# Scan output with channels on the partitions: head pairs in the two 64-column halves, decayed C from DMA rows, skip and gate moved to the second half

**Profile.** One profiled execution on the slowest core, in us unless ns is written; L12 is line 12 of the kernel. 1 busy time (PEld: TensorE's weight loads), 2 busy tenths in 40 slices (PEclk: granted clock), 3 DMA queues, 4 the chain that ended last, 5 costly groups with the idle time before them and its releaser, 6 DMA issues. The chain is left out here.

```text
span 3100.8 us, 54184 instructions
## 1 busy us (share of the span) xinstructions
PE 3018.5 (97%) x18908; PEld 2608.5 (84%) x18908; DVE 2214.0 (71%) x4141; ACT 1725.9 (56%) x3519; POOL 300.3 (10%) x260
## 2 busy tenths in 40 slices
PE   8999999999999999999679999999999999999999
PEld 7888888888888888888458988988988988988988
DVE  6999999999999999999675555545545545545544
ACT  5888788887888878878622332322323323323323
POOL 0111111111111111111000000000000000000000
PEclk8999999999999999999789999999999999999999
DMA  3122212212212221221510110110110110110110
GB/s 112 69 76 96 93 51 96 96 55 89 96 55 89 96 71 73 96 87 56 187 55 31 52 54 30 51 54 30 51 54 28 53 54 27 54 49 33 54 40 15
DMA packets 64913, 201.91 MB, mean 65 GB/s; under 512 B 9600, under 2 KB 11008, under 8 KB 56080
## 3 DMA queue, kind: packets, MB, share of 16 engines
q1 hardware_dynamic: 64800, 200.74, 18.1%
HBM read 149.86 MB, written 50.86 MB: 65 GB/s over the span
## 5 line engine op out<-in xcount | busy, mean ns | idle before, releaser
L1431 PE MATMUL q<-x2T_hi,fc 128*128 128x256 f32 x2048 | 519.0, 287 | 2.3 <-ACT r L1499 1.3
L1432 PE MATMUL q<-x2T_lo,fc 128*128 128x256 f32 x2048 | 508.1, 282 | 0.0
L1443 PE MATMUL q<-proj,r_hi 128*128 128x512 f32 x1024 | 408.6, 399 | 0.0
L1443 PE MATMUL q<-proj,r_lo 128*128 128x512 f32 x1024 | 404.3, 395 | 0.0
L858 DVE SCALAR_TENSOR_TENSOR acc<-raw,cw,acc 128x256 f32<-128x256 f32 x960 | 393.3, 480 | 3.4 <-ACT acc L654 3.4
L109 PE MATMUL ps_x<-xnT_hi,w_hi 128*128 128x256 f32 x1280 | 390.4, 305 | 1.5 <-DVE xnT_lo L802 1.5
L1431 PEld LDWEIGHTS q<-x2T_hi,fc 128*128 128x128 f32 x2048 | 388.3, 190 | 3.0 <-ACT r L1499 1.6
L1432 PEld LDWEIGHTS q<-x2T_lo,fc 128*128 128x128 f32 x2048 | 388.7, 190 | 0.0
L109 PE MATMUL ps_x<-xnT_hi,w_lo 128*128 128x256 f32 x1280 | 362.5, 283 | 0.0
L695 ACT ACTIVATE e_buf<-e_buf,cum 128x128 f32<-128x128 f32 x1024 | 325.6, 393 | 66.2 <-DMA e_buf<-acs_dram 66.2
L109 PE MATMUL ps_x<-xnT_lo,w_hi 128*128 128x256 f32 x1280 | 362.3, 283 | 0.0
(11 more groups left out here) (188 smaller groups left out, 6444.7 us busy)
## 6 DMA issues: line engine op xcount, KB each, us to landing
e_buf<-acs_dram SPq DMA_DIRECT2D x64, 1024.0 KB, 5.8
gated_dram<-y SPq DMA_DIRECT2D x64, 512.0 KB, 2.6
y_in<-gated_dram SPq DMA_DIRECT2D x32, 1024.0 KB, 6.1
x_in<-x_dram SPq DMA_DIRECT2D x32, 512.0 KB, 4.8
x<-x_dram SPq DMA_DIRECT2D x32, 512.0 KB, 3.7
out_dram<-o_buf SPq DMA_DIRECT2D x64, 256.0 KB, 2.0
fc_src<-w_fc_dram SPq DMA_DIRECT2D x4, 1024.0 KB, 7.8
proj_src<-w_proj_dram SPq DMA_DIRECT2D x4, 1024.0 KB, 16.1
```

What stands on the lines that cost most here:

```text
L1431: pe.matmul(dst, w, xnT_hi[:, k, :], start=(k == 0), stop=False)
L1432: pe.matmul(dst, w, xnT_lo[:, k, :], start=False, stop=False)
L1443: ins = pe.matmul(ps_d[c][:, :], t[:, f, c * P:(c + 1) * P], proj[:, f, :], start=(f == 0 and t is r_hi), stop=(f == MF - 1 and t is r_lo))
```

**Old kernel.**

| what | value |
|---|---|
| time, median of 3 runs | 3101.72 us (3100.19 to 3105.39) |
| the profiled execution, its own time | 3102.59 us |
| its span | 3100.8 us |
| PE / weight loads / DVE / ACT busy, whole span | 97% / 84% / 71% / 56% |
| 70 to 1400 us (first program): PE, DVE, ACT busy | 1313.04, 1246.47, 1088.40 of 1330 us |
| 1600 to 3090 us (second program): PE, DVE, ACT busy | 1482.78, 765.07, 475.19 of 1490 us |
| granted clock, both stretches | 1.00 |

**Task.**

```python
def _L0_attn_ref(u, ...):
    zxbcdt = u @ in_proj_w.T                 # z 1024, xBC 1024+256, dt 16
    xBC = silu(conv4(xBC)); dt = softplus(dt_raw + dt_bias); A = -exp(A_log)
    # per chunk of 128 tokens: a = dt * A, A_cs = cumsum(a)
    scores = (C @ B.T) * tril(exp(A_cs_i - A_cs_j)) * dt_j
    y = scores @ x + (C @ state) * exp(A_cs)
    state = state * exp(A_cs[-1]) + B.T @ (x * dt * exp(A_cs[-1] - A_cs))
    y = (y + x * D) * silu(z)
    y = y * rsqrt(mean(y * y) + EPS) * norm_w
    return y @ out_proj_w.T
def _L0_ffn_ref(x, fast_b, w_fc, w_proj, u, v, gate):
    h = bitlinear(x, w_fc) + gate * (x @ v.T @ fast_b.T @ u.T)
    return bitlinear(relu(h) ** 2, w_proj)
x = u + attn(layernorm(u)); x = x + ffn(layernorm(x))
```

**Patch.** The scan's output is now built with channels on the partitions: for each head, the state (64 weight columns) times a decayed C, then x·dt times the masked scores, both into the same 64 rows of a bank, the two heads of a pair in the two halves. The decayed C is made from exp(A_cs) rows that a DMA spreads over the partitions (a second 1 MB broadcast per chunk) and a DVE product with C. z is projected with channels on the partitions, x is taken from the transposes' bank without a copy, and y, z and x are stored as three parts. The second program loads them by four slots, adds the skip and applies the gate on DVE (`gate_y`), splits from there, and forms the mean square by squares on ACT, sums on GpSimd and a product on TensorE; the transposes of y are gone. The warm-up products at the start are removed.

```diff
+                                 ).then_inc(row_stored.sem, 16)
+                    wait(sp, yT_ps, u.back(1), G2)
+                    wait(sp, row_stored, u, 32)
                     for c in range(CH):
-                        wait(sp, intra_ps, u.back(1), (c + 1) * NQ)
+                        if c:
+                            wait(sp, yT_ps, u.back(1), (c + 1) * G2)
                         sp.dma_start(e_buf[:, c].rearrange("p q h i -> p (q h i)"),
-                                     acs_d[u.b, c].rearrange("h i -> (h i)").partition_broadcast(P)
-                                     ).then_inc(bc_loaded[c].sem, 16)
+                                     acs_d[u.b, 0, c].rearrange("h i -> (h i)").partition_broadcast(P)
+                                     ).then_inc(e_loaded[c].sem, 16)
+                        sp.dma_start(c_buf[:, c].rearrange("p h i -> p (h i)"),
+                                     acs_d[u.b, 1, c].rearrange("h i -> (h i)").partition_broadcast(P)
...
+                def heads_out(u, c, g):
+                    wait(pe, yT_copied, u, G2 * c + g - 1)
+                    if c == 0:
+                        wait(pe, st_added, u.back(2), CH * G2)
                     else:
...
-                def off_diagonal(u, c, g):
...
-                    pe.matmul(y_bank(c, 1 + g)[:, :], bcT[:, u.b, 1, c * P:(c + 1) * P],
-                              state[:, u.b, g * 512:(g + 1) * 512], start=True, stop=True
-                              ).then_inc(off_ps.sem, 1)
+                        wait(pe, st_added, u, G2)
+                    wait(pe, c_scaled, u, G2 * c + g + 1)
+                    wait(pe, s_ready, u, G2 * c + g + 1)
+                    wait(pe, xdt_ready, u, G2 * c + g + 1)
+                    for m in range(4):
+                        cols = slice(m * P, (m + 1) * P)
+                        for s in range(2):
+                            h = 8 * g + 2 * m + s
+                            rows = slice(s * HD, (s + 1) * HD)
+                            pe.matmul(ps_y[g][rows, cols], state[:, u.b, h * HD:(h + 1) * HD],
+                                      c_buf[:, c, h, :], start=True, stop=False)
+                        for s in range(2):
+                            h = 8 * g + 2 * m + s
+                            rows = slice(s * HD, (s + 1) * HD)
+                            ins = pe.matmul(ps_y[g][rows, cols], xdt[:, c, h * HD:(h + 1) * HD],
+                                            e_buf[:, c, h // QUAD, h % QUAD, :], start=False, stop=True)
...
-                def intra(u, c, q):
...
-                        hh = q * QUAD + h
-                        o = (hh % 8) * HD
-                        ins = pe.matmul(ps_i[:, o:o + HD], e_buf[:, c, q, h, :],
-                                        xdt[:, hh * HD:(hh + 1) * HD], start=True, stop=True)
-                    ins.then_inc(intra_ps.sem, 1)
...
+                    if more:
+                        project_dt(n)
+                        project_x(n, 0)
+                        project_x(n, 1)
+                        transpose_dt(n)
+                        project_x(n, 2)
+                    heads_out(u, 0, 0)
+                    if more:
+                        project_x(n, 3)
+                    heads_out(u, 0, 1)
+                    new_state(u, 0, 0)
+                    if more:
+                        project_x(n, 4)
+                        cumulate(n)
+                    new_state(u, 0, 1)
+                    if more:
...
+                    heads_out(u, 1, 0)
+                    if more:
+                        project_z(n, 3)
+                    transpose_xn(n.ahead(1), 0)
+                    heads_out(u, 1, 1)
+                    transpose_xn(n.ahead(1), 1)
+                    new_state(u, 1, 0)
...
+                def y_copy(u, c, g):
+                    wait(act, yT_ps, u, G2 * c + g + 1)
+                    wait(act, y_stored, u, 0)
+                    act.activation(yT[:, 4 * g:4 * g + 4, c * P:(c + 1) * P],
+                                   ps_y[g][:, :].rearrange("p (m t) -> p m t", m=4),
+                                   ACT.Copy).then_inc(yT_copied.sem, 1)
...
-                    for q in range(NQ):
-                        decay_exp(u, 0, q)
-                        if more:
-                            raw_copy(n, q)
-                    if more:
+                    decay_exp(u, 0, 0)
+                    decay_exp(u, 0, 1)
+                    if more:
+                        raw_copy(n, 0)
+                    decay_exp(u, 0, 2)
+                    if more:
+                        raw_copy(n, 1)
+                    decay_exp(u, 0, 3)
+                    if more:
+                        softplus(n)
+                        raw_copy(n, 2)
                         silu_x(n, 0)
+                    silu_z(u)
+                    if more:
+                        raw_copy(n, 3)
                         silu_x(n, 1)
+                    y_copy(u, 0, 0)
+                    if more:
                         silu_x(n, 2)
+                    y_copy(u, 0, 1)
+                    if more:
                         raw_copy(n, 4)
-                    silu_z(u)
-                    if more:
                         silu_x(n, 3)
+                        silu_x(n, 4)
+                        exp_cum(n)
                         z_copy(n, 0)
-                        silu_x(n, 4)
                     decay_exp(u, 1, 0)
...
+                def scale_c(u, c, g):
+                    if g == 0:
+                        wait(dve, c_loaded[c], u, 16)
+                        wait(dve, bcT_ready, u, 1)
+                    n = HEADS // G2
+                    rows = c_buf[:, c, g * n:(g + 1) * n, :]
+                    dve.tensor_tensor(rows, rows,
+                                      bcT[:, u.b, 1:2, c * P:(c + 1) * P].to_broadcast([P, n, P]), ALU.mult
+                                      ).then_inc(c_scaled.sem, 1)
...
-                    mask_cb(u, 0)
-                    scale_inputs(u, 0)
+                    mask_cb(u)
+                    scale_x(u, 0, 0)
+                    scale_x(u, 0, 1)
+                    if more:
+                        dt_bias(n)
+                    scale_c(u, 0, 0)
+                    mask(u, 0, 0)
+                    scale_c(u, 0, 1)
                     next_conv(0)
-                    mask(u, 0, 0)
+                    if more:
+                        dt_first(n)
+                    mask(u, 0, 1)
+                    decay_inputs(u, 0)
                     next_conv(1)
-                    from_state(u, 0, 0)
                     next_conv(2)
-                    from_state(u, 0, 1)
+                    if more:
+                        dt_second(n)
                     decay_state(u, 0)
-                    mask(u, 0, 1)
-                    add_intra(u, 0, 0)
+                    add_state(u, 0, 0)
                     next_conv(3)
-                    add_state(u, 0, 0)
-                    if more:
-                        dt_bias(n)
+                    if more:
+                        cum_copy(n)
+                    add_state(u, 0, 1)
                     next_conv(4)
                     if more:
                         keep_history(n)
-                    add_state(u, 0, 1)
-                    add_intra(u, 0, 1)
-                    mask_cb(u, 1)
-                    scale_inputs(u, 1)
-                    if more:
-                        dt_first(n)
+                    scale_c(u, 1, 0)
+                    scale_x(u, 1, 0)
+                    scale_x(u, 1, 1)
+                    mask(u, 1, 0)
                     if more:
                         statistics(n.ahead(1))
...
+                def add_squares(u):
+                    if not u.exists():
+                        return
+                    wait(pool, rms_ps, u.back(1), 1)
+                    wait(pool, sq_ready_y, u, 2)
+                    pool.tensor_tensor(sq_sum[:, :], parts[:, 0, K_X, :], parts[:, 1, K_X, :], ALU.add).then_inc(sq_step.sem, 1)
+                    for i in range(2, SLOTS):
+                        wait(pool, sq_ready_y, u, i + 1)
+                        wait(pool, sq_step, u, i - 1)
+                        pool.tensor_tensor(sq_sum[:, :], sq_sum[:, :], parts[:, i, K_X, :], ALU.add
+                                           ).then_inc(sq_step.sem, 1)
+                    wait(pool, sq_step, u, SLOTS - 1)
+                    pool.tensor_tensor(sq_tok[:, :], sq_sum[:, 0:TOK], sq_sum[:, TOK:2 * TOK], ALU.add
+                                       ).then_inc(sq_step.sem, 1)
...
+                def sum_squares(u):
+                    wait(pe, sq_step, u, SLOTS)
+                    wait(pe, xT_lo_ready, u.back(1), CH)
+                    for c in range(CH):
+                        ins = pe.matmul(ps_t[0][:, c * 32:(c + 1) * 32], sq_tok[:, c * P:(c + 1) * P],
+                                        ones[:, 0:32], start=True, stop=True)
```

(199 more changed lines are left out.)

500 lines of the change are left out of this document (186 added, 314 removed).

**Predicted.** TensorE was taken to set the end before and after in the scan, a DVE and ACT ring to slow the second program. 3102 + 40 (first program) + 290 (second) = about 3430 us, between 3230 and 3610.

**After the run.** Slower: a run takes 18.4% more time than it did.

The kernel with the change takes 3670.77 us (median of 4, 3670.35 to 3671.79) against 3100.95 us before (median of 4, one run more than in the table of the kernel before): a ratio of 1.1835, 95% interval 1.1815 to 1.1856. The profiled execution spans 3668.6 us. Both programs and the preparation between them became longer, by 567.8 us in sum. In the rows PE is TensorE, PEld its weight loads, DVE VectorE, ACT ScalarE, POOL GpSimd and SP the queue that issues transfers; what stands behind `<-` is what an engine waited for.

A forecast was written before the change was run, and what follows sets the result against it.

The forecast's parts named there:

- The main cause: Second program: the new order ties DVE and ACT into a ring for each pair of tile pairs, slower than TensorE's products.
- the second program's term: Second program: 7.3 us a unit, about 9 with gaps between engines and ReLUs in two pieces, or 290 us over 32 units.
- the first program's estimate: Scan: waits give back the about 100 us saved on products and cost 40 us more.
- One turn: Second program: one turn of the DVE and ACT ring takes 6.9 us against 4.3 us of products.
- 26.3 us: Second program: the output projection waits for the fourth low part, three turns and 5.7 us, where the products need 17.1 us.
- the transposes removed: Second program: 16 removed records at 0.118 us return 1.9 us a unit.
- 100 us of product time saved: Scan: TensorE's products fall from 11.3 to 8.2 us a unit, 3.1 us less, about 100 us over 32 units.
- The price of a record: Scan: each of 128 records in alternating 64-column halves costs TensorE 0.064 us, as in the warm-up.
- ACT's order: Scan: the second chunk's exponentials stand behind the last convolution on ACT, so DVE meets it later; part of the waits.
- The way to the other side: Both programs: engines run far enough ahead that TensorE stays the bound, 100 and 60 us saved, 2940 us; faster: chance 0.08.

**Why the direction was right and the size was not.**

The forecast was 3430 us with 3230 to 3610 as range; the kernel took 3670.77 us. The main cause is the one named, at a larger size, and one cause was not seen: an idle time at the first program's loop jump, worth 85 us. Two steps failed, the size of the second program's term and the first program's estimate, each about 110 us too low.

**The main cause: the skip and the gate, moved into the second program, tie DVE (VectorE) and ACT (ScalarE) into a ring, gate - high copy and square of y - ReLU - square - split - low part - split - next gate.** Confirmed. One turn was forecast at 6.9 us and measured at 6.94 us, against 4.3 us of TensorE's products. That the two agree so closely is partly luck: the gate is three passes of 1.6 us in all where 1.4 us stood, and DVE's splits and the low part took 0.2 us less than their summed durations. Putting each gate one pair earlier, with the work unchanged, took 192 us off, and TensorE's wait for ACT in the loop fell from 126.2 us (30 units) to 7.9 us (24 units). The second program as a whole lost 400.4 us.

**The failed step, second program: 9 us a unit, 290 us.** It was 400.4 us; the last unit has no gates behind it, so over 31 units that is about 12.9 us a unit. From the first gate to the output projection it took 27.2 us (2558.59 to 2585.83 us in the trace), where 26.3 us stood in the sum; that was near. Two terms were missing. The ring starts late: the low-rank product ended at 2555.44 us, the first gate began 3.1 us later, behind DVE's low-rank split and output, and TensorE has only 1.4 us of products left for that time. And the idle time costs clock: 0.85 granted in 2503 to 2526 us and 0.79 in 2526 to 2534 us, where 1.00 stood before, so the first half of the projection took 7.3 and 8.4 us in alternate units instead of 5.7. Along the chain that ended last the parts add up: 27.2 us for 17.1 us of products is 10.1, the late start 3.1 - 1.4 = 1.7, the projection's clock 1.6 to 2.7, less 1.4 us for the transposes removed and the sum product added (4 x 0.44 and 0.36 us in the chains): 12.0 to 13.1 us. Counted on TensorE itself, its waits (5.2, 4.2 and 0.5 us a unit) less the same 1.4 us leave about 4 us of the 12.9 for the lower clock; what of this falls inside the ring TensorE would otherwise have waited.

**Breaking the ring did not bring the time back.** DVE's time inside the loop is the second bound: with the gates one pair earlier TensorE still waited 4.1 us a unit for the last low part. It is not DVE's own work alone. In that run the mean cast took 693 ns instead of 423 and the mean skip pass 608 instead of 479, since some of them ran under GpSimd's sums of squares (one such cast took 1.52 us); that is 3.2 us a unit, and no run took the sums away. Taking two gates out of the loop gave 91 us more (3324.5 to 3233.7 us) and left up to 2.9 us of wait a unit; the mean cast fell to 493 ns with it, so the 91 us are not the gates' work alone. Part of the wait stays because the slots are single and the fourth shares its memory with the output buffer: its gate waited up to 1.5 us for the load.

**The failed step, first program: 100 us of product time saved, given back with 40 us on top.** The price of a record was near (0.055 us against 0.064 forecast, 0.118 before), and ACT's order did cost time: with the burst out of the way and the ReLUs of the second chunk set ahead of the last silu, which waits for the last convolution, 68 us came back. The size, 149.8 us instead of 40, was off by a cause that was not in the sum: at every second unit, where TensorE's loop jumps back, it idled 7.1 us, while 3.5 MB of broadcasts, y store and input load filled the DMA engines, and then ran about 5 us at the lower clock. Starting the second chunk's broadcasts, the y store and the input load behind them later took 85 us off. 85 + 68 = 153 us is the first program's loss; without both it ends 3 us ahead of before. The saving of 100 us does not show there all the same: TensorE's waits that are left, 25 us at the jump and 7 us for the scaled x in 600 to 1400 us, are 1.8 us a unit of the 3.1 us forecast as saved; where the rest went was not traced.

The Trainium skill, page "Runtime: NRT & Kernel Launch", section "Instruction fetch mechanics", says that a taken branch whose target is not in the fetched window makes the sequencer fetch the page by DMA before it goes on. The traces agree: at each of nine jumps one 16 KB block of the instruction queue moved in TensorE's idle time, and TensorE started 2.6 to 2.9 us after it, with the burst in place and without. With the burst the block moved 4.7 us after TensorE fell idle (870.33 against 865.63 us), without it right at the jump; that is the difference between 7.1 and 2.5 us. The kernel before moved no block of that queue in 600 to 1400 us, which fits that its jump shows no such idle time; why its loop needed none was not tried. That the block is TensorE's is read from its time alone.

**Preparation of the second program: not in the sum.** It cost 17.6 us; it was not tried apart.

**The way to the other side**, the engines far enough ahead of each other that TensorE stays the bound (2940 us), did not happen in either program. The order of the work kept most of it away, as the lower times of the experiments show; that it is all of it is not shown, since the best of them, 3233.7 us, is still slower than before. Of the 570 us, 436 are traced by runs: 192 + 85 + 68 + 91, within the sum of 3670.8 - 3233.7 = 437. By the traces the remaining 133 us lie in the second program (115 us) and its preparation (18 us), while the first program ends level with before (1505.0 against 1506.1 us). The low part's wait of up to 2.9 us a unit and its clock are in the 115 us; they were not taken apart further.

**What to carry to other kernels.**

Before moving work to engines that look half idle, follow the order of the two engines around one turn: if each waits for the other within a turn, the turn costs the sum of the passes along the ring (6.94 us here, against 4.3 us of products), whatever the engines' busy shares (58% and 48% here). Then add what the new idle time does to the bound engine: where the ring starts, and the clock after each gap. And look at what a burst of transfers meets, a loop's jump included; moving its start by two projections gave 85 us. A third engine counts too: GpSimd's sums made DVE's passes longer.

**What the runs showed of the hardware.**

The idle time of TensorE at its loop's jump was not expected: 7.1 us a time beside 3.5 MB of transfers, 2.5 us without them. It ended 2.6 to 2.9 us after a 16 KB instruction block in both cases; full DMA engines delayed that block by 4.7 us.

GpSimd's sums lengthen DVE's passes. With the gates one pair earlier and the burst later, GpSimd's sum and the DVE cast over it (POOL timeline, then DVE timeline):

```profile
2512.90 1.47 POOL L1385 TENSOR_TENSOR sq_sum<-sq_sum,parts 128x512 f32<-128x512 f32 x1 [2.75 <-ACT parts L1512]
```

```profile
2511.47 0.42 DVE L1626 CAST r_hi<-r 128x512 fp32r<-128x512 f32 x1
...
2513.14 1.52 DVE L1626 CAST r_hi<-r 128x512 fp32r<-128x512 f32 x1
```

The same cast takes 0.42 us alone and 1.52 us when it starts within the sum; it ends at 2514.66 us, 0.3 us after it. The Trainium skill, page "SBUF — State Buffer", section "Who interferes with whom", says that DVE and GpSimd share a pair of SBUF ports, and that in the modes of DVE that use it, which a cast can enter, whoever issues first holds it for the whole instruction. The trace agrees with 1.52 against 0.42 us. In the kernel with the change as it was, no cast met a sum (the longest took 0.43 us), but the last low split of a unit did: it took 1.09 us instead of 0.69 and put the last low part about 0.4 us later.
